# First stage of a fused attention and expert kernel: eight units of two tiles, rows turned on TensorE

### What does this kernel compute?

```python
x = layernorm(x)                       # input of the first layer, 2048 rows x 256 on each core
q = x @ Wq                             # 8 heads of 32
feat = elu(q) + 1                      # both queries and keys
KV   = einsum('nshd,nshv->nhdv', feat, q / L)
Ksum = feat.sum(axis=1)
Z    = 1 / (einsum('nlhd,nhd->nlh', feat, Ksum) + eps)
msg  = einsum('nlhd,nhdv,nlh->nlhv', feat, KV, Z) * L @ Wm
x    = x + layernorm(msg) ; x = x + layernorm(relu(msg @ W1) @ W2)
# then: routing by sim_matrix, expert q/k/v, causal attention, expert output
```

### Which lines change?

The first stage works in eight units of two tiles. The turned copy isn't loaded: TensorE transposes each unit's rows into PSUM (`turn`), ScalarE copies the high part from there (`high`), and VectorE makes the low part (`low`; two of the eight splits were GpSimd's before). The rows come in four pieces of 256 KB and two of 512 KB. The projection has four rotating PSUM banks as before, the turned rows two. The four order texts are new. Scratch buffers that lay in the old turned copy have their own space, and the last four expert weights no longer wait for it.

```diff
-PE_FIRST = (four blocks, two halves each; fold_weights between them)
+PE_FIRST = """turn:0 turn:1 project_q:0 turn:2 project_q:1 turn:3 project_q:2 turn:4 project_q:3 values_keys:0 turn:5
+    project_q:4 values_keys:1 turn:6 project_q:5 values_keys:2 turn:7 project_q:6 values_keys:3 project_q:7
+    values_keys:4 fold_weights:0 values_keys:5 sim_norms fold_weights:1 values_keys:6 turn_features fold_weights:2 values_keys:7
     turn_kv den fold_gw:0 fold_gw:1 turn_scaled key_sums fold_g"""
+DVE_FIRST = """centre_wq low:0 wq_low stats_of:0 moments:0 low:1 stats_of:1 moments:1 low:2 stats_of:2 moments:2
+    negatives:0 low:3 features:0 stats_of:3 moments:3 negatives:1 low:4 features:1 stats_of:4 moments:4
+    negatives:2 low:5 features:2 stats_of:5 moments:5 negatives:3 low:6 features:3 stats_of:6 moments:6 negatives:4 low:7
+    features:4 stats_of:7 moments:7 negatives:5 features:5 sim_square negatives:6 features:6
+    sim_sum negatives:7 features:7 sim_split key_column masked_kv key_heads w2_low kvT_copy
     den scaled_features gw_low:0 gw_low:1 f_low g_low"""
+ACT_FIRST = """high:0 wq_high high:1 high:2 scaled_queries:0 exps:0 high:3 scaled_queries:1 exps:1 high:4 scaled_queries:2
+    exps:2 high:5 scaled_queries:3 exps:3 high:6 scaled_queries:4 exps:4 high:7 scaled_queries:5 exps:5
+    scaled_queries:6 exps:6 fold_copy:0 scaled_queries:7 exps:7 base:0 fold_copy:1 high_weights:0 w2_high base:1
     features_turned gate_exp fold_copy:2 gw_high:0 gw_high:1 f_high key_sums g_high"""
...
+            for u in range(SINGLE):
+                half = slice(u % 2 * FIRST, (u % 2 + 1) * FIRST)
+                sp.dma_start(x[:, of_unit(u), :], t["x_in"][u // 2, :, half, :]).then_inc(x_in[u], 16)
+            for b in range(SINGLE // 2, NB):
+                sp.dma_start(x[:, tiles(b), :], t["x_in"][b, :, :, :]).then_inc(x_in[SINGLE // 2 + b], 16)
...
+            def low(u):
+                dve.wait_ge(hi_ready.sem, hi_ready.at(u))
+                dve.tensor_tensor(xT_lo[:, u % 4, :, :], turn_bank(u), xT_hi[:, u % 4, :, :].bitcast(F32), ALU.subtract).then_inc(lo_ready.sem, 1)
+            def negatives(u):
+                dve.wait_ge(q_copied.sem, q_copied.at(u))
+                dve.wait_ge(feat_ready.sem, feat_ready.at(u - 2))
+                dve.tensor_scalar(by_half(below[:, u % 2, :, :]), values(u), 0.0, None, ALU.min).then_inc(neg_ready.sem, 1)
+            def features(u):
+                dve.wait_ge(exp_ready.sem, exp_ready.at(u))
...
+            def high(u):
+                act.wait_ge(turned.sem, turned.at(u))
+                act.wait_ge(q_done.sem, q_done.at(u - 4))
+                act.activation(xT_hi[:, u % 4, :, :], turn_bank(u), ACT.Copy).then_inc(hi_ready.sem, 1)
+            def exps(u):
+                act.wait_ge(neg_ready.sem, neg_ready.at(u))
+                act.activation(below[:, u % 2, :, :], below[:, u % 2, :, :], ACT.Exp).then_inc(exp_ready.sem, 1)
...
+            def turn(u):
+                pe.wait_ge(rows_in(u), 16)
+                pe.wait_ge(lo_ready.sem, lo_ready.at(u - 2))
+                for half in range(2):
+                    for i in range(FIRST):
+                        last = pe.transpose(turn_bank(u)[:, half, i * P:(i + 1) * P], x[:, u * FIRST + i, half * P:(half + 1) * P], ident[:, :])
+                last.then_inc(turned.sem, 1)
```

More of the change, by code:

```diff
@@ L40 @@
 GATE = 2 * E
+UNITS = ALL // PAIR_TILES
+SINGLE = 4
 LN_EPS = 1e-5
@@ L147 @@
     features_turned gate_exp fold_copy:2 gw_high:0 gw_high:1 f_high key_sums g_high"""
-POOL_FIRST = """order_tables row_scales:0 split_low:2 base_scales:0 row_scales:1 split_low:3 base_scales:1 row_scales:2 triangle
-    row_scales:3 sim_norm bias_sum base_scales:2 key_diagonal:0 base_scales:3 key_diagonal:1 sigmoid"""
+POOL_FIRST = """row_scales:0 row_scales:1 order_tables row_scales:2 base_scales:0 row_scales:3 base_scales:1 row_scales:4
+    base_scales:2 row_scales:5 base_scales:3 row_scales:6 base_scales:4 row_scales:7 base_scales:5 triangle
+    sim_norm bias_sum base_scales:6 key_diagonal:0 base_scales:7 key_diagonal:1 sigmoid"""
@@ L164, in stage1 @@
         c = Ctx(nc, st, "a_", sems)
[L165 to L177, removed]
+        stats = c.sb("stats", [P, 4, FIRST, 6])
+        mv = c.sb("mv", [P, 4, FIRST, 2])
+        ve = c.sb("ve", [P, 4, FIRST])
+        negmu = c.sb("negmu", [P, 4, FIRST])
+        xT_hi, xT_lo = (t[n][:, :].rearrange("p (u h n) -> p u h n", u=4, h=2) for n in ("kT_hi", "kT_lo"))
         wq_hi, wq_lo = (t[n][:, 0:2 * C].rearrange("p (h n) -> p h n", h=2) for n in ("qT_hi", "qT_lo"))
         below = c.sb("below", [P, 2, 2, C])
-        q = c.sb("q", [P, 2, TILES, 2, V1])
+        q = c.sb("q", [P, 4, FIRST, 2, V1])
         w2_raw = c.sb("w2_raw", [P, 4, C])
         touched = c.sb("touched", [P, 1])
-        wq_raw = w_raw[:, RAW - 1, 0:2 * C].rearrange("p (h n) -> p h n", h=2)
+        wq_raw = c.sb("wq_raw", [P, 2, C])
         wm = c.sb("wm", [P, 2, C])
@@ L193, in stage1 @@
         wmT = c.sb("wmT", [P, 2, C])
-        featT = xt_near[:, 0, 0, :].rearrange("p (h n) -> p h n", h=2)
-        fz = xt_near[:, 1, 0, :].rearrange("p (t n) -> p t n", t=FIRST)
-        ksdiag = xt_near[:, 1, 1, 0:2 * P].rearrange("p (h n) -> p h n", h=2)
+        featT = c.sb("featT", [P, 2, PAIR])[:, :, :]
+        fz = c.sb("fz0", [P, FIRST, C])[:, :, :]
+        ksdiag = c.sb("ksdiag", [P, 2, P])[:, :, :]
         w1, ww = (t["wo_raw"][:, k * 4 * C:(k + 1) * 4 * C].rearrange("p (h n) -> p h n", h=2) for k in range(2))
@@ L214, in stage1 @@
         w2_in = c.sem("w2_in")
-        xT_in = [[c.sem(f"xT_in0_{h}") for h in range(2)]] + [[c.sem(f"xT_in{b}")] for b in range(1, NB)]
-        x_in = [[c.sem(f"x_in0_{k}") for k in range(2)]] + [[c.sem(f"x_in{b}")] for b in range(1, NB)]
+        x_in = [c.sem(f"x_in{n}") for n in range(SINGLE + (UNITS - SINGLE) // 2)]
         consts = c.sem("consts")
@@ L228, in stage1 @@
         gate_dve = c.sem("gate_dve")
-        st_ready = c.flag("st_ready", TILES)
-        mv_ready = c.flag("mv_ready", TILES)
+        st_ready = c.flag("st_ready", FIRST)
+        mv_ready = c.flag("mv_ready", FIRST)
         scale_steps = c.flag("scale_steps", 2)
         base_steps = c.flag("base_steps", 3)
-        hi_ready = c.flag("hi_ready", 2)
-        lo_near = Tally(c.sem("lo_near"), [2, 2, 1, 1])
+        turned = c.flag("turned", 1)
+        hi_ready = c.flag("hi_ready", 1)
         lo_ready = c.flag("lo_ready", 1)
[L236 to L240, removed]
+        q_done = c.flag("q_done", 1)
+        q_copied = c.flag("q_copied", FIRST)
+        neg_ready = c.flag("neg_ready", 1)
+        exp_ready = c.flag("exp_ready", 1)
+        feat_ready = c.flag("feat_ready", 1)
         kv_read = c.flag("kv_read", 1)
@@ L268, in run, with of_unit, rows_in, turn_bank @@
                 steps[name](*parts)
[L270 to L276, removed]
+        def of_unit(u):
+            return slice(u * FIRST, (u + 1) * FIRST)
+        def rows_in(u):
+            return x_in[u if u < SINGLE else SINGLE + (u - SINGLE) // 2]
+        def turn_bank(u):
+            return misc[u % 2][:, :].rearrange("p (h n) -> p h n", h=2)
         den_bank = qp[0][:, 0, 0:FIRST * HEADS].rearrange("p (t k) -> p t k", t=FIRST)
@@ L289, in fold_bank, with values @@
             return misc[(1, 0, 1)[n]]
-        def values(b, i, n=2):
-            return q[:, b % 2, i:i + n, :, 0:P]
+        def values(u):
+            return q[:, u % 4, :, :, 0:P]
         def by_half(a):
@@ L367, in order_tables, with row_scales, base_scales @@
                     pool.memset(t["beaten"][:, :, e, E:E + 1], float(e)).then_inc(tables, 1)
-            def row_scales(b):
-                p = b % 2
-                pool.wait_ge(mv_ready.sem, mv_ready.at(b))
+            def row_scales(u):
+                p = u % 4
+                pool.wait_ge(mv_ready.sem, mv_ready.at(u))
                 pool.tensor_scalar(ve[:, p, :], mv[:, p, :, 1], LN_EPS, None, ALU.add).then_inc(scale_steps.sem, 1)
[L374 to L388, removed]
+                pool.wait_ge(scale_steps.sem, scale_steps.at(u, 1))
+                pool.tensor_tensor(rstd[:, of_unit(u)], ve[:, p, :], t["minus_half"][:, 0:FIRST], ALU.pow).then_inc(scale_steps.sem, 1)
+            def base_scales(u):
+                pool.tensor_scalar(negmu[:, u % 4, :], mv[:, u % 4, :, 0], -1.0, None, ALU.mult).then_inc(base_steps.sem, 1)
+                pool.wait_ge(scale_steps.sem, scale_steps.at(u))
+                pool.tensor_scalar(grow[:, of_unit(u)], rstd[:, of_unit(u)], 1.0, None, ALU.add).then_inc(base_steps.sem, 1)
+                pool.wait_ge(base_steps.sem, base_steps.at(u, 1))
+                pool.tensor_tensor(shift[:, of_unit(u)], negmu[:, u % 4, :], rstd[:, of_unit(u)], ALU.mult).then_inc(base_steps.sem, 1)
             def sim_norm():
@@ L412, in gpsimd @@
             run(POOL_FIRST, dict(triangle=triangle, order_tables=order_tables, row_scales=row_scales, base_scales=base_scales,
```

(113 more changed lines are left out.)

29 lines of the change are left out of this document (8 added, 21 removed).

### Where does the old version spend its time?

The page is one execution under the profiler, slowest core; times in us unless marked ns, Lnnn a source line. Parts: engine busy times, 40 slices in busy tenths (PEclk is TensorE's granted clock), DMA queues, the critical chain, the costliest instruction groups (busy, mean ns, idle before and its releaser), DMA issues.

```text
span 299.2 us, 7207 instructions; the slowest of 8 cores (296.5 to 299.2 us)
## 1 busy us (share of the span) xinstructions
PE 278.7 (93%) x1906; PEld 261.3 (87%) x1906; DVE 226.8 (76%) x617; ACT 123.2 (41%) x282; POOL 168.3 (56%) x316
## 2 busy tenths in 40 slices
PE   8579999889799999999999999999999998999992
PEld 7479869788799999999999999999989876799871
DVE  0489678897987696887787787688897697767664
ACT  2267955247244216315314214204132576655441
POOL 3087796688787766748647647437112117532173
PEclk9979999999999999999999999999999999999998
DMA  5999612000000000000000000000000000010101
GB/s 150 293 336 283 209 41 110 2 0 2 2 3 1 0 2 1 3 0 2 1 2 2 3 0 2 1 2 1 3 0 0 4 0 2 0 36 2 36 30 43
DMA packets 5270, 12.06 MB, mean 40 GB/s; under 512 B 752, under 2 KB 2416, under 8 KB 5104
## 3 DMA queue, kind: packets, MB, share of 16 engines
q1 hardware_dynamic: 5232, 11.61, 12.5%
HBM read 10.56 MB, written 1.05 MB: 39 GB/s over the span
## 4 chain that ended last, share of the span: by engine, by line
PE 76%; issue 6%; POOL 5%; DVE 5%; DMA 3%; ACT 2%; SPq 1%; POOLq 0%; DVEq 0%; ACTq 0%
PE b_X L106 32%; PE b_F L106 17%; PE c_S L106 7%; PE a_qp L106 3%; DMA x<-x_in 3%; PE a_kvp L634 2%; PE c_Y L106 2%; PE c_T L1910 2%; POOL x L1786 2%; PE b_X L1533 2%; PE b_X L1535 1%; PE c_T L106 1%; PE b_X L1534 1%; POOL b_rstd L1056 1%; PE a_misc L670 1%
## 5 line engine op out<-in xcount | busy, mean ns | idle before, releaser
L106 PE MATMUL b_X<-w_lo,b_h2T_hi 128*128 128x384 f32 x224 | 71.0, 317 | 0.3 <-DVE b_acc L1419 0.2
L106 PE MATMUL b_X<-w_hi,b_h2T_hi 128*128 128x384 f32 x224 | 69.1, 309 | 0.0
L106 PE MATMUL b_X<-w_hi,b_h2T_lo 128*128 128x384 f32 x224 | 68.8, 307 | 0.0
L1419 DVE SCALAR_TENSOR_TENSOR b_acc<-b_X,b_mask,b_acc 128x384 f32<-128x384 f32 x112 | 59.0, 543 | 11.1 <-PE b_X L106 6.7
L106 PEld LDWEIGHTS b_X<-w_lo,b_h2T_hi 128*128 128x128 f32 x224 | 42.1, 188 | 2.1 <-issue 2.0
L106 PEld LDWEIGHTS b_X<-w_hi,b_h2T_hi 128*128 128x128 f32 x224 | 42.2, 188 | 0.1
L106 PEld LDWEIGHTS b_X<-w_hi,b_h2T_lo 128*128 128x128 f32 x224 | 42.1, 188 | 0.0
L1786 POOL TENSOR_TENSOR x<-x,c_term 128x256 f32<-128x256 f32 x24 | 17.7, 737 | 22.0 <-ACT c_term L1826 19.6
L1054 POOL TENSOR_SCALAR b_ve<-b_mv 128x2 f32<-128x2 f32 x24 | 6.0, 250 | 29.3 <-DVE b_mv L1303 28.6
L1056 POOL TENSOR_TENSOR b_rstd<-b_ve,minus_half 128x2 f32<-128x2 f32 x24 | 17.9, 747 | 3.6
L1196 ACT ACTIVATE b_u<-x,b_negmur,b_rstd 128x256 f32<-128x256 f32 x14 | 7.7, 595 | 26.5 <-POOL b_negmur L1087 26.5
(11 more groups left out here) (296 smaller groups left out, 866.6 us busy)
## 6 DMA issues: line engine op xcount, KB each, us to landing
x<-x_in SPq DMA_DIRECT2D x3, 512.0 KB, 12.0
raw_early<-Wkvq SPq DMA_DIRECT2D x4, 384.0 KB, 15.8
w_raw<-Wkvq SPq DMA_DIRECT2D x4, 384.0 KB, 12.2
w_raw<-xT_in SPq DMA_DIRECT2D x2, 512.0 KB, 11.1
wo_raw<-Wo SPq DMA_DIRECT2D x1, 1024.0 KB, 5.6
out<-x SPq DMA_DIRECT2D x4, 256.0 KB, 2.5
a_xT<-xT_in SPq DMA_DIRECT2D x2, 256.0 KB, 5.2
a_xT<-xT_in SPq DMA_DIRECT2D x1, 512.0 KB, 8.3
```

Of the source, the lines that this page charges most:

```text
L106: last = eng.matmul(out, a, b, start=(begin and i == 0), stop=(end and i == n - 1))
L1419: dve.scalar_tensor_tensor(out=acc[:, b % 2, i, 0:w], in0=expert_bank(k)[:, 0:w], scalar=mask[:, b % 2, i, e:e + 1], in1=acc[:, b % 2, i, ...
```

### How fast was the old version?

| what | before |
|---|---|
| time, median | 301.31 us |
| the profiled execution: time; span of its slowest core | 300.76 us; 299.2 us |
| spans of the 8 cores | 296.5 to 299.2 us |
| busy over the span: PE, DVE, ACT, POOL | 93%, 76%, 41%, 56% |
| PE busy from 15 to 20, 20 to 25, 25 to 30, 30 to 35, 35 to 40 us | 3.49, 5.00, 5.00, 5.00, 4.90 us |
| granted clock in these stretches | 0.75, 0.91, 1.00, 1.00, 1.00 |
| DVE busy in these stretches | 3.96, 4.90, 4.32, 3.40, 3.53 us |
| four 128x128 transposes in the chain (L662) | 0.44 us |

### What did the forecast say?

TensorE bound the first stage before; a loop between VectorE and ScalarE was to decide after the change. KV turned 8.7 us later, with 1.0 us hidden: 301.3 + 8.7 - 1.0 = 309.0 us, range 304.3 to 311.5.

### Did it help?

New time over old: 1.0381, so slower.

The changed kernel takes 312.46 us (median of 4 runs, 312.15 to 312.65); the kernel before took 301.16 us beside it. The ratio is 1.0381, 95% interval 1.0349 to 1.0413: slower by about 11.3 us. In this and the later medians of ratios, runs in which a die was disturbed are left out.

What follows compares the result with a forecast made beforehand.

Steps and rivals of the forecast that it cites:

- the loop: First stage, between VectorE and ScalarE: VectorE stands 1.35 us a round, rounds take about 4.2 us, sixth minimum at 37 us.
- The start: Beginning of the first stage: TensorE's fillers end at 8.47 us, and the first minimum ends near 16 us.
- The last three units and the folds: End of the first stage: units end by 42.5 us, folds near 46.8 us, KV turned at 47.5 us.
- Later stages hide perhaps 1 us of it: Behind the turn of KV: later stages take back perhaps 1 us of its 8.7 us delay.
- The other side: First stage: VectorE's 2.9 us a unit sets the pace, KV complete 1.5 us sooner, 299.8 us; chance of faster 0.10.

### Why the prediction missed its size, and what made the kernel slower

**The main cause** is the order of the steps on ScalarE and VectorE in the new first stage: of the 12.1 us by which the stretch from the first minimum (VectorE's first step on a unit, min with 0) to the turn of KV grew (19.3 to 31.4 us, medians of the cores), 7.1 us came back when the orders alone were changed. ScalarE makes the exponential of unit u before the high part of unit u+3, and VectorE can't go on from its minimum to its low part before both are done. In the trace of the change VectorE stands 1.31 us in each of five rounds, and a round takes 4.0 us. With the high part put ahead of the exponential, nothing else changed, the round fell to 2.91 us and the stretch to 26.0 us. With the transposes done twice in both orders, so that on some cores of each the readout of KV (the steps between its last sum and the second stage) ran at the upper clock, that one swap was worth 5.4 us from the first minimum to the end on those cores (medians of 293.93 and 288.56 us). With the features also taken one unit later, so that no exponential is waited for in the rounds, the stretch fell to 24.3 us and the time to 306.3 us: of the 11.3 us by which the change was slower than the kernel before, 6.1 us are left.

**The rest.** Even so ordered, the stretch takes 5.0 us more than in the kernel before. TensorE, which has 19.3 us of work in those 19.3 us, has 22.4 us of work in 24.3 us: 3.1 us more work and 1.9 us of waits. Four of the eight turns lie in the stretch (1.8 us), and with them some ten projection products (1.1 us) that the kernel before made ahead of its first minimum. In the last rounds TensorE is full: 2.77 us are its turn 0.44, projection 1.43 and values 0.90 us, and doing the transposes twice lengthened such a round by 0.42 us. So the loads that the change takes away were replaced by work on the engine that bounds this stage, and the earlier start (1.8 us) is too small a return. That the weight folds, which now use the PSUM banks of the turned rows and so come at the end, have a part in the 1.9 us was not tried apart.

The second stage loses some 1.6 us on every core, whatever the order of the first: from its first product to the end each core takes 256.2 to 256.8 us in all seven traces of kernels that turn the rows on TensorE, against 254.8 to 255.1 us before. So the loop isn't its cause. In it, one step of VectorE on 128x16 numbers takes 1.28 us in place of 0.17 us on all cores, and VectorE's first statistics start 0.4 us later behind the first product. Why, and whether these two account for all of it, stays open.

**Point by point.**

- The start. The first minimum was forecast to end near 16 us; it ended at 17.3 us on the slowest core, at 15.8 us on the median core. That is near, and in part luck: TensorE's fillers ended at 7.06 us on the slowest core in place of the 8.47 us that were carried over, and the granted clock of 0.66 from 10 to 15 us, behind a wait of 1.84 us, was not in the sum (the first projection took 2.69 us there; at full clock it takes 1.43).
- The loop. 1.35 us of standing and rounds of 4.2 us were forecast, with the sixth minimum at 37 us; it was 1.31 us, 4.0 us (the first 4.4), and the sixth minimum started at 37.26 us on the slowest core. The mechanism is right. The features took 0.69 us in place of 0.78, and the shorter rounds made up part of the late start.
- The last three units and the folds. The last features were to end at 42.5 us and KV to be turned at 47.5 us; it was 43.8 and 48.23 us. The three units had in them, beside the exponentials, a wait of 0.52 us for the copies of the last unit; the folds and the readout then took 0.6 us less than forecast.
- The step that failed: "Later stages hide perhaps 1 us of it". The prediction gave no row for it, and they hid nothing: they added 1.9 us. The lag of the slowest core was 9.7 us at the turn of KV (48.23 - 38.58), 10.2 us at the first product of the second stage (54.33 - 44.15) and 11.6 us at the end. 0.5 us of it are in the readout of KV: the split of W2, 1.21 us on VectorE, had run beside the last weight fold and now stands between the key sums and the copy of the turned KV. That was readable before, from the order text and the trace of the kernel before. The other 1.4 us are the second stage's, whose cause stays open. 1 us of credit in place of 1.9 us of debit, with a lag at the turn of KV that was forecast as 8.7 us and came out at 9.7, is the whole miss: 309.0 + 1.0 + 1.9 + 1.0 = 312.9, measured 312.46 us.
- What was in no sum: the granted clock in the readout. It didn't touch the slowest core of the traced execution. In the other three timed executions the slowest core had a mean granted clock of 0.984 to 0.985, as the traced cores with a slow readout had (0.985 and 0.986), and these took some 1.4 us longer than the rest from the first minimum to the end. How much of the 312.46 us that makes is not shown.
- The other side. If the high part seldom held VectorE, its own work of 2.9 us a unit was to set the pace, KV was to be complete 1.5 us sooner and the time to be 299.8 us. The kernel in which no exponential is waited for in the rounds comes nearest to that: its round of 2.77 us is close to the 2.9, but KV is turned 3.2 us later than in the kernel before (39.95 against 36.71 us on the median core), and the time is 306.3 us. The sum of that rival had no term for TensorE's added work.

### What carries over to other kernels?

When each engine works in a fixed order, walk the order texts of two engines side by side: a step that waits for the other engine, placed ahead of a step the other engine waits for, makes a loop whose round is the sum of both, while every engine shows idle time. Before a load is replaced by work, see which engine is full in that stage; if it is the one that gets the work, the load can be the cheaper of the two, as here, where even the best order tried stayed 6.1 us behind. And don't credit later stages with hiding a delay unless a row shows slack there: look instead for work that was covered by what is being moved.

### What did the runs show of the hardware?

The clock granted to TensorE in the readout of KV differed from core to core and from kernel to kernel, in one traced execution of each. The readout's four wide products took 1.95 to 1.96 us on six cores of eight in the change (3.1 and 3.5 us on the other two), 2.7 to 3.7 us on all eight with the high parts put ahead of the exponentials, and 1.95 us on seven of eight with that swap and the transposes done twice. In the change's own order, doing the transposes twice went the other way: 2.7 to 3.5 us on five cores of eight in place of two.

On core 0 with the swap, the granted clock fell to 0.74 and 0.50, towards 1.2 GHz, in the two stretches from 42 to 46 us, after TensorE had been busy 1.15 of 2 us. In the change it stayed at 1.00 on core 0 behind stretches of 1.38 and 1.34 of 2 us, but on core 2 it fell to 0.79 and 0.50 behind stretches of 1.81 and 1.34 of 2 us. So the busy time just before doesn't tell these cases apart.

The Trainium skill, "TensorE: Matmul & The Clock Gate", in Part 1 on the clock gate, says that "the default state is throttled, and activity releases the throttle". Of the three pairs of kernels with and without doubled transposes, one agrees with more activity keeping the clock up (one core at the lower level in place of eight, with the swap alone), and two don't (five cores in place of two in the change's order, three in place of two in the deeper order, in which the features come one unit later). What decides between the two levels here stays open.
